# Gated cross-attention block on one core: smaller second scan group, one batch's maxima spread by matmuls, another order of the gate chain and the end

## The chip, the cores and the metric

The kernel runs on one core of a Trainium2 chip. The metric is the device time of one execution in microseconds; the time of the kernel before is the median of three runs. A core has TensorE (matmuls, PE), VectorE (DVE), ScalarE (ACT), GpSimd (POOL) and SyncE (SP), which here only issues DMAs. The engines run their own instruction streams in order and meet at semaphores.

## The reference

Sixteen batches of 256 rows and 256 columns, four heads of 64. For a batch, with x normalised over its columns as the query and ctx as key and value:

```python
ig = concat([q, k, v]) @ igate_kernel + igate_bias
fg = concat([q, k, v]) @ fgate_kernel + fgate_bias
cs = cumsum(log_sigmoid(fg))
log_D = where(ltr, cs - cs.T, -inf) + ig.T
D = exp(log_D - max(log_D))
C = (q @ k.T) / 8 * D
h = C / (max(abs(sum(C)), exp(-max(log_D))) + 1e-6) @ v
x = x + tanh(g_xattn) * layernorm_per_head(h) * outnorm_scale
x = x + tanh(g_ffn) * layernorm(x) @ sign(weight).T
```

The row maximum of log_D is a running maximum along the row of a = ig - cs, so one scan for each head and batch gives it.

## The kernel before, in words

All arithmetic is float32. A batch is handled in these pieces, each a small function for the engine that it runs on:

- `stats1` and `norm1` (VectorE) with `row_rsqrt` (ScalarE) normalise x; `turn_x` (TensorE) transposes it into `bank_x`, `copy_qT` (ScalarE) copies it to `QT`.
- `gates` (TensorE, into `bank_f`), `copy_rows`, `turn_gates`, `copy_gates` make the gate values `G` of the batch.
- The gate chain works on a *group* of batches (`GROUPS`): `gate_bias` (VectorE, writes `gf` and `gi`), `soft_forget` (ScalarE, gabs, gexp, gln), `log_forget` (VectorE), `summed_gates` (TensorE), `copy_a` (ScalarE), `running_max` (VectorE, the scan into `m_row`), `turn_cols` (TensorE), `copy_cols` (ScalarE), `max_exponent` (VectorE), `exp_floor` (ScalarE), `clamp_floor` (GpSimd).
- A batch's maxima have to stand in all 128 partitions. For batches 0 to 3 `spread_m` does this with matmuls (two calls for a batch, `ps_m` says in which bank); for the others SP writes the group's `m_row` to memory (`save_m`) and reads it back broadcast (`load_m`, into `m_all`, two buffers).
- `decay_exp(n, h)` (ScalarE, two activations) makes D of one head, `mask` (GpSimd) clears what is above the diagonal, `scores` (TensorE, `bank_a`) makes q k^T of two heads, `decay` (VectorE) multiplies, `values` (TensorE, `bank_n`) multiplies with v, which `centre_v` (GpSimd) prepared.
- `head_abs`, `squares`, `norm_square`, `head_rsqrt` (ScalarE) and `head_max`, `head_squares`, `head_z`, `head_norm` (VectorE) normalise the head; `residual_scale` and `residual_add` (GpSimd) add to X; for the last batch `last_residual` does it on VectorE.
- `stats2`, `turn2`, `copy_x2T`, `ffn` (TensorE, `bank_f`) and `final` (VectorE) make the second part; `store` (SP) writes out.

`take_x` makes a TensorE user of `bank_x` wait until the last reader of it is done. The order on each engine is written out by hand: a prologue, then a loop over n from 3 to 16 on every engine, then an end. In step n TensorE does scores of batch n, values of n - 1, turn2 and ffn of n - 3, and turn_x and gates of p = n + 8 while p is below 16. `chain(n, part)` says for which group part 0, 1 or 2 of the gate chain stands in step n. In ffn(n) TensorE also waits for `gates_copied` of batch n + 11 and for `out_done` of the batch before, since all share `bank_f`.

Of the kernel before, what the change touches and what calls it, by code (L numbers as in the profile page):

```python
# [6 lines left out]
P = 128  # L7
# [5 lines left out]
GROUPS = ((0, 3), (3, 7), (7, 11), (11, 15), (15, 16))  # L13
# [16 lines left out]
def build(nc, x, ctx, ctxT, consts_a, consts_b, out):  # L30
# [11 lines left out]
    with es:  # L42
# [82 lines left out]
        def ps_ffn(n, k):  # L125
            return (bank_a[0] if k and n == B - 1 else bank_f)[:, k * H:(k + 1) * H]
# [60 lines left out]
        def chain(n, part):  # L187

            return {3: 2, 7: 3, 9: 4}.get(n - part)
# [5 lines left out]
        def _(sp):  # L195
# [46 lines left out]
            load_k(9)
# [5 lines left out]
            load_m(4)  # L248
            load_ctx(6)
            load_m(5)  # L250
            load_x(12)
            load_k(11)
            for n in range(3, LAST):
# [10 lines left out]
                if chain(n, 1) is not None:  # L264
                    save_m(chain(n, 1))
# [76 lines left out]
        def _(dve):  # L342
# [162 lines left out]
            gate_bias(1)  # L505
            stats1(10)
            norm1(9)
            log_forget(1)
# [21 lines left out]
            for n in range(3, B + 1):  # L530
# [3 lines left out]
                if has(n - 4):  # L534
                    final(n - 4)
# [527 lines left out]
```

## Time and profile before

| | us |
|---|---|
| median of 3 runs | 190.62 (190.12 to 191.93) |
| the profiled execution | 190.05 |
| its span | 188.3 |
| TensorE busy in it | 166.2 (88%) |
| VectorE busy | 130.1 (69%) |
| ScalarE busy | 105.3 (56%) |
| GpSimd busy | 77.2 (41%) |

Busy time counts an instruction from its start to its end; matmuls overlap, so the sum of their durations is more than the engine's busy time. What stands in square brackets behind a row of the timeline is the idle time of that engine just before it, and who ended it. The granted clock of TensorE is given as a share of 2.4 GHz; 0.50 is 1.2 GHz.

### The profile page before, as it was taken

To read this page: it belongs to the slowest core of one execution; us is meant where nothing else is said; L and a number is where in the kernel's file an instruction comes from. 1 tells how busy PE (TensorE), PEld (TensorE's weight loads), DVE (VectorE), ACT (ScalarE), POOL (GpSimd) and SP (SyncE) were. 2 spreads that over 40 slices of the span, in tenths; PEclk is the share of its full clock that TensorE was granted. 3 is DMA by queue.
4 is the path that set the end of the run, shared out by engine and by line. 5 is a ranking of instruction groups with operands and counts; after the bars stand their busy time and mean duration, and the time that the engine had idled before them with its cause. 6 is when DMAs were issued, how large, how long until landed. Compare 5 with 4: busy or idle time off the path is not lost.

```text
span 188.3 us, 3703 instructions
## 1 busy us (share of the span) xinstructions
PE 166.2 (88%) x1202; PEld 133.4 (71%) x1202; DVE 130.1 (69%) x363; ACT 105.3 (56%) x360; POOL 77.2 (41%) x91
## 2 busy tenths in 40 slices
PE   7796998976997899999999799977999999999084
PEld 6464666755786667878888588864898889898063
DVE  0958559428528848787887467964799798796932
ACT  2465495633457556486865776366667767343310
POOL 3024045304234635245657361846194474355000
PEclk9999999995799969999999999996999999999969
DMA  5999960001880002548555152715151341011013
GB/s 174 354 349 362 348 197 0 3 0 49 282 284 5 0 0 100 185 128 226 159 164 176 50 155 71 183 41 171 58 164 57 117 167 59 2 56 56 0 56 111
DMA packets 19706, 24.11 MB, mean 128 GB/s; under 512 B 1332, under 2 KB 18024, under 8 KB 19688
## 3 DMA queue, kind: packets, MB, share of 16 engines
q1 hardware_dynamic: 18456, 22.67, 38.4%
q10 hardware_dynamic: 1232, 1.22, 2.1%
q8 instruction: 9, 0.15, 0.3%
q14 instruction: 9, 0.07, 0.1%
HBM read 19.64 MB, written 4.25 MB: 127 GB/s over the span
## 4 chain that ended last, share of the span: by engine, by line
PE 71%; DVE 13%; ACT 8%; issue 5%; DMA 2%; POOL 0%; DVEq 0%; ACTq 0%; POOLq 0%
PE bank_f L904 14%; PE bank_a L872 13%; PE bank_n L885 8%; PE bank_x L776 7%; PE bank_n L887 7%; PE bank_n L886 7%; PE bank_f L805 4%; PE bank_n L857 3%; DVE xn L355 2%; PE bank_f L812 2%; DMA X<-in_x 2%; ACT QT L587 2%; DVE bst L346 1%; ACT D L634 1%; PE bank_x L826 1%
## 5 line engine op out<-in xcount | busy, mean ns | idle before, releaser
L390 DVE TENSOR_TENSOR D<-bank_a,D 128x384 f32<-128x384 f32 x64 | 32.6, 551 | 25.4 <-PE bank_a L872 20.6
L290 POOL TENSOR_SCALAR_AFFINE_SELECT D<-D 128x512 f32<-128x512 f32 x32 | 20.6, 642 | 55.0 <-ACT D L634 55.0
L904 PE MATMUL bank_f<-w_ffn,x2T 128*128 128x256 f32 x124 | 33.5, 418 | 7.7 <-DVE X L439 4.7
L904 PEld LDWEIGHTS bank_f<-w_ffn,x2T 128*128 128x128 f32 x124 | 24.1, 205 | 11.5 <-issue 7.5
L872 PE MATMUL bank_a<-QT,KT 64*128 64x256 f32 (+1 forms) x256 | 30.7, 360 | 0.3 <-DVE D L390 0.3
L872 PEld LDWEIGHTS bank_a<-QT,KT 64*128 64x128 f32 x256 | 22.9, 193 | 8.2 <-issue 4.7
L281 POOL TENSOR_TENSOR V<-ctx_in,G 128x512 f32<-128x512 f32 x16 | 16.7, 1041 | 29.2 <-DMA ctx_in<-in_ctx 29.2
L885 PE MATMUL bank_n<-V,D 128*128 128x65 f32 x128 | 25.3, 280 | 0.0
L887 PE MATMUL bank_n<-V,D 128*128 128x65 f32 x128 | 25.0, 277 | 0.0
L886 PE MATMUL bank_n<-V,D 128*128 128x65 f32 x128 | 25.0, 277 | 0.0
L633 ACT ACTIVATE D<-m_all,cols 128x256 f32<-128x256 f32 x48 | 24.1, 502 | 0.1
L885 PEld LDWEIGHTS bank_n<-V,D 128*128 128x128 f32 x128 | 19.7, 192 | 5.5 <-issue 3.3
L296 POOL TENSOR_TENSOR hsc<-hn,scale_g 128x512 f32<-128x512 f32 x15 | 19.1, 1270 | 9.0 <-DVE hn L411 9.0
L886 PEld LDWEIGHTS bank_n<-V,D 128*128 128x128 f32 x128 | 19.7, 194 | 0.0
L887 PEld LDWEIGHTS bank_n<-V,D 128*128 128x128 f32 x128 | 19.7, 194 | 0.0
L301 POOL TENSOR_TENSOR X<-hsc,X 128x512 f32<-128x512 f32 x15 | 19.0, 1270 | 1.2
L634 ACT ACTIVATE D<-m_all,cols 128x128 f32<-128x128 f32 x48 | 18.6, 388 | 0.0
L659 ACT COPY x2T<-bank_x 128x512 f32<-128x512 f32 x16 | 9.3, 583 | 14.7 <-PE bank_x L776 14.6
L355 DVE TENSOR_SCALAR xn<-X,mve,rs 128x256 f32<-128x256 f32 x32 | 14.2, 485 | 3.5 <-ACT rs L582 3.5
L439 DVE SCALAR_TENSOR_TENSOR X<-bank_f,rs,X 128x256 f32<-128x256 f32 x31 | 13.5, 475 | 4.5 <-PE bank_f L904 4.4
L346 DVE BATCH_NORM_STATS2 bst<-X 128x6 f32<-128x256 f32 x32 | 11.9, 413 | 4.5 <-DMA X<-in_x 4.4
L396 DVE SCALAR_TENSOR_TENSOR nmax<-absd,floor 128x8 f32<-128x8 f32 x16 | 5.7, 357 | 11.3 <-ACT absd L639 10.9
(105 smaller groups left out, 268.2 us busy)
## 6 DMA issues: line engine op xcount, KB each, us to landing
m_all<-m_scratch SPq DMA_DIRECT2D x12, 512.0 KB, 4.3
X<-in_x SPq DMA_DIRECT2D x16, 256.0 KB, 7.5
ctx_in<-in_ctx SPq DMA_DIRECT2D x16, 256.0 KB, 6.6
out<-X SPq DMA_DIRECT2D x15, 256.0 KB, 2.3
KT<-in_ctxT SPq DMA_DIRECT2D x12, 256.0 KB, 7.7
KT<-in_ctxT ACTq DMA_DIRECT2D x4, 256.0 KB, 6.4
cb<-in_cb SPq DMA_DIRECT2D x1, 448.0 KB, 7.6
out<-X SPq DMA_DIRECT2D x2, 128.0 KB, 1.7
```

Of the source, the lines that this page charges most:

```text
L290: nc.gpsimd.affine_select(out=diag, in_=diag, compare_op=ALU.is_ge, fill=0.0, base=0, pattern=[[0, 4], [1, P]], channel_multiplier=-1).the ...
L296: nc.gpsimd.tensor_tensor(hsc[:], hn[:].rearrange("p k h d -> p k (h d)"), scale_g[:].unsqueeze(1).to_broadcast([P, NBLK, H]), ALU.mult).t ...
L301: nc.gpsimd.tensor_tensor(X[:, n], hsc[:], X[:, n], ALU.add).then_inc(x2_done, 1)
L355: nc.vector.tensor_scalar(xn[p % 2][:, k, :], X[:, p, k, :], mve[:, p, k, 0:1], rs[:, p, k:k + 1], ALU.subtract, ALU.mult).then_inc(xn_don ...
L390: nc.vector.tensor_tensor(D[n % 3][:, h, 0:DW], bank_a[h % 2][:, 0:DW], D[n % 3][:, h, 0:DW], ALU.mult).then_inc(c_done, 1)
L633: nc.scalar.activation(D[u][:, h, 0:S], m, ACT.Exp, bias=cols[:, g, 0, 0, r:r + 1], scale=-1.0)
L634: nc.scalar.activation(D[u][:, h, S:DW], m[:, P:S], ACT.Exp, bias=cols[:, g, 0, 1, r:r + 1], scale=-1.0).then_inc(d_done, 1)
L872: last = nc.tensor.matmul(bank_a[v][:, lo:hi], KT[r, n % NK, h // 2, blk * P:(blk + 1) * P], QT[r, n % NQ, h // 2, blk * P:S], start=True, ...
L885: nc.tensor.matmul(ps_num[n % 2][:, 0, h, :], D[u][:, h, 0:P], V1[:, n, 0, h, :], start=True, stop=True)
L886: nc.tensor.matmul(ps_num[n % 2][:, 1, h, :], D[u][:, h, P:S], V1[:, n, 0, h, :], start=True, stop=False)
L887: last = nc.tensor.matmul(ps_num[n % 2][:, 1, h, :], D[u][:, h, S:DW], V1[:, n, 1, h, :], start=False, stop=True)
L904: last = nc.tensor.matmul(ps_ffn(n, k), x2T[n % 2][:, c, k * P:(k + 1) * P], w_ffn[:, c, :], start=(c == 0), stop=(c == NCH - 1))
```

## The change

`GROUPS` goes from 3, 4, 4, 4, 1 batches to 3, 3, 4, 4, 2. Only batch 0's maxima are spread by matmuls; `save_m(0)`, `load_m(1)` and `load_m(2)` bring those of batches 1 and 2, `load_m(3)` those of 3. SP issues them between `load_k(7)` and `load_x(8)`. The prologue is ordered anew on all engines and has more `keep_warm` calls (matmuls on zeros whose result nobody reads). In the loop the parts of the gate chain stand elsewhere. In the end, ffn(14) and ffn(15) use other banks, and stats2(15) stands ahead of final(13).

```diff
-GROUPS = ((0, 3), (3, 7), (7, 11), (11, 15), (15, 16))
+GROUPS = ((0, 3), (3, 6), (6, 10), (10, 14), (14, 16))
...
-            return (bank_a[0] if k and n == B - 1 else bank_f)[:, k * H:(k + 1) * H]
+            bank = bank_a[0] if n == B - 2 else bank_a[1] if n == B - 1 and k == 0 else bank_f
+            return bank[:, k * H:(k + 1) * H]
...
-            return {3: 2, 7: 3, 9: 4}.get(n - part)
+            return {3: 2, 6: 3, 8: 4}.get(n - part)
...
+            load_k(7)
+            save_m(0)
+            load_m(1)
+            load_m(2)
             load_x(8)
...
             for n in range(3, LAST):
                 if n + 4 < B:
                     load_ctx(n + 4)
+                if chain(n, 1) is not None:
+                    save_m(chain(n, 1))
+                if n + 2 < B:
+                    load_m(n + 2)
                 if n >= 4:
                     store(n - 4)
-                if 6 <= n + 2 < B:
-                    load_m(n + 2)
...
             for n in range(3, B + 1):
+                if chain(n, 0) is not None:
+                    gate_bias(chain(n, 0))
                 if has(n):
                     decay(n, 0)
                     decay(n, 1)
-                if has(n - 4):
-                    final(n - 4)
-                head_norm(n - 2)
+                else:
+                    head_norm(n - 2)
+                final(n - 4) if has(n - 4) else None
+                if has(n):
+                    head_norm(n - 2)
+                if chain(n, 1) is not None:
+                    running_max(chain(n, 1))
...
-                if chain(n, 0) is not None:
-                    gate_bias(chain(n, 0))
+                if n + 9 < B:
+                    norm1(n + 9)
                 if chain(n, 2) is not None:
                     max_exponent(chain(n, 2))
-                if n + 9 < B:
-                    norm1(n + 9)
-                if chain(n, 1) is not None:
-                    running_max(chain(n, 1))
...
             stats2(B - 2)
+            stats2(B - 1)
             final(B - 3)
-            stats2(B - 1)
             final(B - 2)
...
                 values(n - 1, 2)
-                if chain(n, 1) is not None:
-                    summed_gates(chain(n, 1))
                 if has(n):
                     scores(n, 2)
                 if has(p):
                     turn_gates(p)
+                if chain(n, 1) is not None:
+                    turn_cols(chain(n, 1))
                 values(n - 1, 3)
                 ffn(n - 3)
-                if chain(n, 1) is not None:
-                    turn_cols(chain(n, 1))
+                if chain(n, 0) is not None:
+                    summed_gates(chain(n, 0))
+            pe.wait_ge(hn_done, B - 1)
+            keep_warm(2, bank_n[0][:, 1, :])
             turn2(B - 2)
+            keep_warm(1, bank_n[0][:, 1, :])
             ffn(B - 2)
             turn2(B - 1)
+            keep_warm(1, bank_n[0][:, 1, :])
             ffn(B - 1)
```

On VectorE the start of step 3, before; gf and gi are gate_bias(2), D the decay products of batch 3, hn head_norm(1):

```order
71 L467 TENSOR_SCALAR w_ffn<-w_neg,tanh_g 128x512
72 L390 TENSOR_TENSOR D<-bank_a,D 128x384 x2
73 L411 TENSOR_TENSOR hn<-bank_n,hrs 128x512
74 L346 BN_STATS bst<-X 128x6 x2
75 L349 BN_AGGR mve<-bst 128x2 x2
76 L429 BN_STATS bst<-X 128x6 x2
77 L432 BN_AGGR mve<-bst 128x2 x2
78 L390 TENSOR_TENSOR D<-bank_a,D 128x384 x2
79 L362 TENSOR_TENSOR gf<-G,ca 128x32
80 L362 TENSOR_TENSOR gi<-G,ca 128x32
```

And the same place in the changed kernel:

```order
71 L470 TENSOR_SCALAR w_ffn<-w_neg,tanh_g 128x512
72 L365 TENSOR_TENSOR gf<-G,ca 128x32
73 L365 TENSOR_TENSOR gi<-G,ca 128x32
74 L393 TENSOR_TENSOR D<-bank_a,D 128x384 x2
75 L414 TENSOR_TENSOR hn<-bank_n,hrs 128x512
76 L349 BN_STATS bst<-X 128x6 x2
```

gf and gi moved from behind the four products of the step to ahead of them.

On TensorE the last part of the program, before; L904 is ffn, L776 turn2:

```order
385 L904 MATMUL bank_f<-w_ffn,x2T 128x256 x4
386 L776 MATMUL bank_x<-ca,X 128x128 x4
387 L904 MATMUL bank_f<-w_ffn,x2T 128x256 x4
388 L776 MATMUL bank_x<-ca,X 128x128 x4
389 L904 MATMUL bank_f<-w_ffn,x2T 128x256 x2
390 L904 MATMUL bank_a<-w_ffn,x2T 128x256 x2
```

And in the changed kernel, where L905 is ffn, L786 turn2 and L865 keep_warm:

```order
384 L905 MATMUL bank_f<-w_ffn,x2T 128x256 x4
385 L865 MATMUL bank_n<-warm_in 128x256 x2
386 L786 MATMUL bank_x<-ca,X 128x128 x4
387 L865 MATMUL bank_n<-warm_in 128x256
388 L905 MATMUL bank_a<-w_ffn,x2T 128x256 x4
389 L786 MATMUL bank_x<-ca,X 128x128 x4
390 L865 MATMUL bank_n<-warm_in 128x256
391 L905 MATMUL bank_a<-w_ffn,x2T 128x256 x2
392 L905 MATMUL bank_f<-w_ffn,x2T 128x256 x2
```

ffn(14) went from bank_f to bank_a, the first half of ffn(15) too, and its second half stands in bank_f.

On TensorE in the prologue, before, from turn_cols(0) (L840) on; L857 is spread_m, L805 gates, L776 turn_x, L812 turn_gates, L872 scores:

```order
31 L840 MATMUL bank_n<-ca,m_row 128x12 x2
32 L857 MATMUL bank_n<-m_row,ca 128x256 x2
33 L805 MATMUL bank_f<-QT,ca 32x256 x2
34 L805 MATMUL bank_f<-KT,wk 32x256 x2
35 L857 MATMUL bank_n<-m_row,ca 128x256 x2
36 L776 MATMUL bank_x<-ca,xn 128x128 x4
37 L812 MATMUL bank_f<-ca,rows 128x12 x2
38 L857 MATMUL bank_n<-m_row,ca 128x256 x2
39 L805 MATMUL bank_f<-QT,ca 32x256 x2
40 L805 MATMUL bank_f<-KT,wk 32x256 x2
41 L872 MATMUL bank_a<-QT,KT 128x256 x2
42 L872 MATMUL bank_a<-QT,KT 128x128 x2
```

And in the changed kernel, where L858 is spread_m, L786 turn_x, L822 turn_gates, L865 keep_warm, L815 gates, L873 scores:

```order
30 L850 MATMUL bank_n<-ca,m_row 128x12 x2
31 L858 MATMUL bank_n<-m_row,ca 128x256 x2
32 L786 MATMUL bank_x<-ca,xn 128x128 x4
33 L858 MATMUL bank_n<-m_row,ca 128x256 x2
34 L822 MATMUL bank_f<-ca,rows 128x12 x2
35 L865 MATMUL bank_n<-warm_in 128x256
36 L815 MATMUL bank_f<-QT,ca 32x256 x2
37 L815 MATMUL bank_f<-KT,wk 32x256 x2
38 L786 MATMUL bank_x<-ca,xn 128x128 x4
39 L865 MATMUL bank_n<-warm_in 128x256
40 L822 MATMUL bank_f<-ca,rows 128x12 x2
41 L873 MATMUL bank_a<-QT,KT 128x256 x2
```

Two spread_m calls stay, those of batch 0; the third, of batch 1, is gone, and keep_warm stands between the others.

## Rows read from the trace of the kernel before

**Rows 1.** Busy time of each engine by stretch, with instructions, granted clock, DMA share, GB/s.
```profile
17.30:57.30 40.00, 35.76 (x266) 27.61 (x266) 23.37 (x69) 21.73 (x79) 12.37 (x15) 0.91 0.47 152
57.30:173.60 116.30, 109.93 (x829) 91.96 (x829) 89.00 (x234) 72.75 (x243) 61.23 (x66) 0.97 0.34 103
173.60:188.30 14.70, 6.69 (x25) 4.91 (x23) 7.68 (x23) 2.55 (x10) 0.00 (x0) 0.88 0.16 54
43.00:49.80 6.80, 5.77 (x26) 4.88 (x26) 5.97 (x16) 1.83 (x7) 3.25 (x3) 0.53 0.40 130
```

**Rows 2.** Timeline of TensorE: start, length, line, operation, count; L872 scores, L904 ffn.
```profile
66.36 3.61 PE L904 MATMUL bank_f<-w_ffn,x2T 128*128 128x256 f32 x8 [1.18 <-issue]
...
88.56 0.92 PE L872 MATMUL bank_a<-QT,KT 64*128 64x256 f32 x8
...
97.00 0.92 PE L872 MATMUL bank_a<-QT,KT 64*128 64x256 f32 x8
...
104.91 1.97 PE L904 MATMUL bank_f<-w_ffn,x2T 128*128 128x256 f32 x8 [1.17 <-issue]
106.81 0.92 PE L872 MATMUL bank_a<-QT,KT 64*128 64x256 f32 x8
...
122.24 0.92 PE L872 MATMUL bank_a<-QT,KT 64*128 64x256 f32 x8
...
128.27 1.01 PE L826 MATMUL bank_x<-cb,logf 128*4 128x256 f32 x2 [2.56 <-ACT x2T L659]
...
134.69 0.92 PE L872 MATMUL bank_a<-QT,KT 64*128 64x256 f32 x8
```

**Rows 3.** Timeline of all engines in step 7, gate_bias(3) and soft_forget(3).
```profile
103.45 0.18 DVE L362 TENSOR_TENSOR gf<-G,ca 128x32 f32<-128x32 f32 x1
...
103.66 0.23 ACT L601 ACTIVATE gabs<-gf 128x32 f32<-128x32 f32 x1 [1.72 <-DVE gf L362]
```

**Rows 4.** Timeline of all engines in step 9, gate_bias(4) beside residual_add.
```profile
120.61 1.26 POOL L301 TENSOR_TENSOR X<-hsc,X 128x512 f32<-128x512 f32 x1
120.68 1.21 DVE L362 TENSOR_TENSOR gf<-G,ca 128x8 f32<-128x8 f32 x1
```

**Rows 5.** Timelines of TensorE and VectorE in step 5, ffn(2) and head_z(4).
```profile
86.68 1.95 PE L904 MATMUL bank_f<-w_ffn,x2T 128*128 128x256 f32 x8
...
88.74 0.17 DVE L406 SCALAR_TENSOR_TENSOR zed<-ssq,nsq 128x8 f32<-128x8 f32 x1
```

**Rows 6.** Timeline of TensorE in the prologue: spread_m, turn_gates, turn_cols(1).
```profile
39.62 1.13 PE L857 MATMUL bank_n<-m_row,ca 128*128 128x256 f32 x4
41.84 0.61 PE L812 MATMUL bank_f<-ca,rows 128*128 128x12 f32 x4 [1.08 <-ACT rows L592]
44.03 0.36 PE L840 MATMUL bank_x<-ca,a_row 16*128 16x16 f32 x2 [1.58 <-DVE m_row L377]
```

**Rows 7.** Timeline of SP: save_m(1), load_m(4); then landing times of all load_m.
```profile
43.95 0.35 SPq L210 DMA_DIRECT2D m_scratch<-m_row  x1
45.41 0.35 SPq L216 DMA_DIRECT2D m_all<-m_scratch  x1
...
DMA to landing us min/median/max: 3.7/4.3/6.8
```

**Rows 8.** Timeline of all engines in the end.
```profile
176.39 0.69 DVE L423 TENSOR_TENSOR X<-hsc,X 128x512 f32<-128x512 f32 x1
177.00 0.74 DVE L429 BATCH_NORM_STATS2 bst<-X 128x6 f32<-128x256 f32 x2
...
178.89 3.50 PE L904 MATMUL bank_f<-w_ffn,x2T 128*128 128x256 f32 x8 [4.68 <-DVE X L439]
...
182.19 0.79 PE L776 MATMUL bank_x<-ca,X 128*128 128x128 f32 x4
183.01 0.58 ACT L659 COPY x2T<-bank_x 128x512 f32<-128x512 f32 x1 [4.58 <-PE bank_x L776]
...
185.69 0.48 DVE L439 SCALAR_TENSOR_TENSOR X<-bank_a,rs,X 128x256 f32<-128x256 f32 x1 [0.31 <-PE bank_a L904]
```

More of the change, by code:

```diff
@@ L480, in _ @@
             norm1(3)
+            stats1(5)
+            norm1(4)
             gate_bias(0)
-            stats1(5)
+            stats1(6)
             log_forget(0)
-            norm1(4)
-            stats1(6)
             norm1(5)
@@ L488, in _ @@
             norm1(6)
+            stats1(7)
             tanh_half(0)
-            stats1(7)
             decay(0, 0)
             decay(0, 1)
-            max_exponent(0)
-            norm1(7)
             stats1(8)
+            gate_bias(1)
             decay(0, 2)
             decay(0, 3)
-            norm1(8)
-            tanh_half(1)
-            stats1(9)
+            norm1(7)
+            log_forget(1)
+            max_exponent(0)
             decay(1, 0)
             decay(1, 1)
[L505 to L508, printed above, removed]
+            norm1(8)
+            running_max(1)
             decay(1, 2)
             decay(1, 3)
+            stats1(9)
+            stats1(10)
+            tanh_half(1)
             head_max(0)
@@ L513, in _ @@
             head_z(0)
-            running_max(1)
-            norm1(10)
+            norm1(9)
             head_norm(0)
@@ L519, in _ @@
             decay(2, 1)
-            stats1(11)
+            norm1(10)
             weight_signs()
-            max_exponent(1)
             decay(2, 2)
             decay(2, 3)
+            stats1(11)
+            max_exponent(1)
             head_max(1)
@@ L756, in _ @@
                     copy_gates(p)
+                if chain(n, 1) is not None:
+                    copy_cols(chain(n, 1))
                 if n + 1 < B:
                     decay_exp(n + 1, 3)
+                if n == B:
+                    copy_x2T(n - 3)
                 head_abs(n - 1)
@@ L920, in _ @@
             turn_x(0)
-            keep_warm(1)
+            keep_warm(1, bank_n[0][:, 1, :])
             gates(0)
@@ L931, in _ @@
             turn_gates(2)
+            turn_x(4)
             gates(3)
             summed_gates(0)
-            turn_x(4)
             turn_gates(3)
+            keep_warm(1)
             gates(4)
             scores(0, 0)
+            turn_cols(0)
+            spread_m(0)
             turn_x(5)
+            spread_m(2)
             turn_gates(4)
-            turn_cols(0)
-            spread_m(0, 0)
+            keep_warm(1)
             gates(5)
-            spread_m(0, 2)
             turn_x(6)
+            keep_warm(1)
             turn_gates(5)
-            spread_m(1, 0)
+            scores(0, 2)
             gates(6)
-            scores(0, 2)
-            spread_m(1, 2)
+            keep_warm(2)
             turn_gates(6)
@@ L954, in _ @@
             scores(1, 0)
-            gates(7)
-            spread_m(2, 0)
             values(0, 0)
             values(0, 1)
-            turn_x(8)
-            turn_gates(7)
+            gates(7)
+            summed_gates(1)
             scores(1, 2)
             values(0, 2)
+            turn_gates(7)
+            turn_x(8)
+            values(0, 3)
             gates(8)
-            values(0, 3)
-            summed_gates(1)
-            spread_m(2, 2)
+            turn_cols(1)
+            keep_warm(1)
             turn_gates(8)
-            turn_cols(1)
             scores(2, 0)
```

137 lines of the change are left out of this document (62 added, 75 removed).

## The prediction

> **What bounds the kernel now.** I read the busy time by stretch first. A "step" n is one pass of the loop over n on TensorE; it begins with scores(n, 0). In [rows 1] the span has three parts: a prologue up to scores(3, 0) at 57.28, steps 3 to 16 up to the end of ffn(13) at 173.6, and an end of 14.7 us. In the steps TensorE is busy 109.93 of 116.30 us, VectorE 89.00 and ScalarE 72.75: TensorE bounds them. In the prologue TensorE shows 35.76 of 40.00 us behind 17.3, but at a granted clock of 0.91. In the end it shows 6.69 of 14.70: there a dependence chain decides.
>
> Next the timeline of TensorE, for the length of each step. An ordinary step with a new batch p = n + 8 is 97.00 - 88.56 = 8.44 us [rows 2]. Steps that carry a part of a gate chain are longer: step 7 is 106.81 - 97.00 = 9.81 us with no matmul more than step 6, and step 10 is 134.69 - 122.24 = 12.45 us. In steps 3, 7 and 10 TensorE stands idle ahead of one block: 1.18 us ahead of ffn(0) at 66.36, 1.17 us ahead of ffn(4) at 104.91, 2.56 us ahead of summed_gates(4) at 128.27 [rows 2]. ffn(0) then takes 3.61 us where 1.78 is usual (86.68 to the next scores at 88.56, less the overlap), which is half clock.
>
> What holds them is read from VectorE and ScalarE [rows 3]. At 103.66 gabs of soft_forget had waited 1.72 us for gf of gate_bias(3), which stood on VectorE behind all four decay products of the step. Behind soft_forget on ScalarE stands copy_gates, and ffn waits for gates_copied. In step 9 gf comes at 120.68 and takes 1.21 us [rows 4]; the same wait makes ScalarE late, and copy_x2T, for which summed_gates(4) waits, comes late in step 10.
>
> **The change part by part.** The profiled execution took 190.05 us with a span of 188.3; the three timed runs have a median of 190.62, 0.6 above it. I sum against 190.05.
>
> 1. *Gate chain.* gate_bias goes to the head of its step (3, 6, 8 for groups 2, 3, 4; group 4 one step earlier), summed_gates from the middle of the next step to the end of its own, running_max and turn_cols into the middle of the next. With gf ready at the head, soft_forget waits for nothing. Gone: step 3 1.18 + (3.61 - 1.78) = 3.0; step 7 1.2; step 10 12.45 less 6.85 (a step without p) and less 1.5 for its chain matmuls = 4.1. Together -8.3. The chain matmuls themselves stay.
>  New waits: (a) summed_gates now stands behind ffn(n - 3), while log_forget stands behind head_z(n - 1) on VectorE. In an ordinary step ffn starts at 86.68 and head_z at 88.74 [rows 5], so logf is ready about 2.2 to 2.3 us after ffn starts, and ffn is over after 1.8: 0.5 us, three times, +1.5. Behind the waiting matmul stands scores(n + 1, 0), so it is paid in full. (b) Group 2 is now batches 6 to 9, so load_m(6) stands in step 4 and is wanted at the head of step 5. running_max(2) ends about 4.1 us into step 4 (the products begin 0.9 us in, then 1.0 + 0.9 + 0.7 + 0.7). From the end of the scan to the issue of the broadcast is 1.5 us (43.92 to 45.41) and its landing takes 3.7 to 4.3 [rows 7]: 9.3 to 9.9 us into a step that lasts 8.8, so 0.5 to 1.1 into step 5. ScalarE comes to decay_exp(6, 0) 0.7 us into it and has 0.5 us to spare ahead of turn2: 0 to 1.5, I take +0.3. (c) turn_cols(4) in step 9 stands 4.25 us in and needs a scan that ends 4.0 to 5.9 us in: 0 to 1.6, +0.5. Net of part 1: -8.3 + 2.3 = -6.0.
>  The scan now stands where the GpSimd residual starts. [Rows 4] show what that can cost: gf, 8 elements a partition, took 1.21 us and ended with the GpSimd addition beside it, against 0.18 in [rows 3]. The Trainium skill, SBUF — State Buffer, section "SBUF: two separate sides", says that a VectorE operation with two SBUF inputs and a GpSimd operation share one port pair under an exclusive lock, so that the later one waits for the whole of the other. By that rule every moved scan could wait 1.3 us; the row agrees with the rule, which is why (b) and (c) reach to 1.5 and 1.6.
>
> 2. *End.* Now final(13) waits for rs and stands behind stats2(14) on VectorE; ffn(14) shares bank_f with ffn(13) and waits 4.68 us for it, then runs 3.50 us at half clock [rows 8]; turn2(15), ready since X at 176.39 + 0.69 = 177.08, starts at 182.19. After the change ffn(14) has bank_a[0] and runs ahead of 177.1. turn2(15) then runs at 177.1 to 177.7. VectorE does stats2(14) from 177.08 to 178.0 (the row at 177.00, and two short ones behind it), ScalarE its rsqrt (0.45 us) and then copy_x2T(15) to 179.05 (0.58). ffn(15, 0) in bank_a[1] to 180.0; ffn(15, 1) needs final(13), two products of 0.48 us on VectorE behind stats2(15), 178.9 to 179.8, and ends at 181.0. The last product 181.0 to 181.5. Now it ends at 185.69 + 0.48 = 186.17: -4.7. At half clock in both halves of ffn(15) it would be -3.1. The two keep_warm pieces ahead of turn2(14) and ffn(14) (0.9 and 0.5 us) lie in TensorE's wait for X(15).
>
> 3. *Prologue.* Removed: spread_m for batches 1 to 3, six calls of four matmul instructions, 1.07 us a call to the next start at full clock (0.27 an instruction; [rows 6] shows one, whose modelled end lies 0.06 later): -6.4. Their maxima now come by save_m and load_m: 1.5 + 3.7 to 4.3 us behind the scan. Scan 0 ends near 18.4 us, so m of batch 1 is there at about 24.2, and ScalarE, which begins with it at about 26.2, does not wait: 0. SP stands in the wait for scan 0 and holds back load_x(8) and all behind it, some 6 to 9 us; x8 then lands near 26, where stats1(8) is wanted: 0 to +1.3, taken in the wait below. Group 1's chain (now batches 3 to 5) runs some 8 us earlier and no longer holds TensorE: the idle 1.08 us ahead of 41.84 and 1.58 us ahead of 44.03 [rows 6] go, -2.7, and with them the half clock from 43.0 to 49.8, which costs 5.77 x 0.47 = 2.7 us [rows 1]. Added: six keep_warm pieces of 0.53, half of them on the path: +1.6. New waits, found by walking the new order with the durations of before: turn_x(7) for norm1(7), now behind stats1(8) and all of decay(0): +1.5; turn_x(9) for norm1(9), behind head_z(0), which waits for norm_square(0) behind two more operations on ScalarE: +2.8, with half a spell of half clock, +1.3. Sum -4.6; I take -4.5. The walk itself puts scores(3, 0) at 51.5, -5.8. From below 0 bounds the gain (the chain of the other engines rules), from above 13.3: 6.4 of spreads, the 4.2 us in which TensorE is idle and the 2.7 of half clock [rows 1].
>  In step 3 turn_x(11) waits for w_neg as before; VectorE reaches it with a little more ahead of it, and log_forget(2) later: +0.3.
>
> Sum: 190.05 - 6.0 - 4.7 - 4.5 + 0.3 = **175.2 us**.
>
> The edits to ps_ffn and to the memset of m_row (half its 0.5 us, on GpSimd ahead of anything wanted) cost nothing beyond this. centre_v(4) ahead of mask(1, 2) waits for load_ctx(4), which comes by about 32 where the mask is wanted at 34: 0.
>
> **The rivals.**
> A. *The chain's waits come back elsewhere.* For it: (a), (b), (c) at their upper ends, by the lock of [rows 4]: 3 x 1.0 + 1.5 + 1.6 = 6.1 in place of 2.3, each followed by the half clock as at 66.36 (1.8 once): 175.2 + 5.6 = 180.8, some half of it 178. Against: ScalarE and VectorE have 0.6 us or more to spare in each step.
> B. *The prologue gains nothing.* VectorE's order is heavier ahead of norm1(7) and norm1(9), and the idle spells bring the clock down twice: 175.2 + 4.5 = 179.7. For it: VectorE has 23.37 us busy in 40 with many waits between engines; against: 6.4 us of matmuls are gone.
> C. *Slower: the clock stays at half through the prologue.* Without the spreads TensorE has more gaps. It has about 25 us of work between 18 and 51 us; at 1.2 GHz, as at 43.0 to 49.8 [rows 1], that is 50, less some 8 us of gaps that it fills: +17, 192.5. It decides only if the clock falls near 20 us and never comes back; a single spell costs 2.7. Against: 0.91 is granted in the prologue [rows 1] with gaps of 1.6 us [rows 6], and keep_warm fills most.
> D. *The end keeps its length*, as TensorE is cold or VectorE late: 175.2 + 4.7 = 179.9.
>
> **How the numbers follow.** Forecast (172 to 178) 0.64, A 0.14, B 0.12, D 0.04, C 0.03, and 0.03 for a mix near 190. The range leaves out C, the mix and little of the others: 171.5 to 181. About 1% is what can be told from no change: faster 0.94, same 0.03, slower 0.03.
>
> **What would show it.** Steps 3, 7 and 10 without an idle piece over 0.6 us ahead of ffn or summed_gates, and gabs with no wait for gf; a wait of about 0.5 us for logf ahead of the chain matmuls in steps 3, 6 and 8; scores(3, 0) near 52.8; decay_exp(1, 0) without a wait for its broadcast; the end from ffn(13) to the last record 10.0 us, with turn2(15) right behind X(15). Wrong would be: a granted clock near 0.5 for more than 8 us, ScalarE waiting over 1.5 us for m_all, or TensorE waiting over 4 us in all for xn in the prologue.

## The result, and the profile after

| | before | after |
|---|---|---|
| median, us | 190.37 (4 executions) | 195.25 (4 executions, 192.76 to 196.95) |
| span of the profiled execution | 188.3 | 193.9 |
| mean granted clock in it | 0.955 | 0.886 |
| lost by it, (1 - clock) x span | 8.5 | 22.1 |

The ratio is 1.024, 95% interval 1.018 to 1.030. Executions of one kernel differ by how often the clock falls in them, and a ratio compares only those of each kernel near its fastest, so that a median can lie some us above what the ratio gives. The change made the kernel slower, by 2.4%, clear of no change; 175.2 was forecast, 181 was the upper end. The last row of the table says where to look: the span without what the clock took is 179.8 us before and 171.8 after. That figure is an estimate, and it takes off too much, since a faster TensorE waits more for the others: the changed kernel with its two waits filled (e3 below), at full clock throughout, has a span of 175.6 us.

The granted clock in the page of the kernel after, in tenths, in 40 equal slices of 4.85 us:

```profile
PEclk9999998599655555999995599999999999999999
```

Busy time by stretch, columns as in [rows 1]. The first three lines are prologue, steps and end, the last three are the stretches in which the clock was down:

```profile
17.30:60.25 42.95, 37.89 (x255) 28.77 (x252) 23.16 (x64) 22.10 (x76) 13.01 (x15) 0.80 0.47 150
60.25:184.00 123.75, 119.53 (x830) 99.66 (x830) 90.63 (x233) 72.76 (x244) 62.38 (x66) 0.89 0.33 108
184.00:193.90 9.90, 6.73 (x33) 4.96 (x31) 7.29 (x22) 2.65 (x10) 0.00 (x0) 1.00 0.24 79
30.50:40.50 10.00, 8.98 (x52) 6.42 (x52) 4.63 (x12) 4.64 (x16) 2.63 (x4) 0.66 0.41 131
49.50:77.50 28.00, 27.60 (x128) 21.28 (x128) 15.09 (x42) 12.02 (x43) 10.97 (x12) 0.51 0.20 67
101.00:111.50 10.50, 10.50 (x43) 7.62 (x43) 4.70 (x17) 4.60 (x18) 4.79 (x5) 0.51 0.25 76
```

The end is 9.90 us, as forecast (10.0). The prologue ends at 60.25 in place of 57.28, and in the 28 us from 49.5 on the granted clock is 0.51, that is 1.2 GHz for 27.3 us, while TensorE's busy time is 27.60: it hardly waits there, it only computes at half speed. What came just ahead of each stretch, from TensorE's timeline:

```profile
31.52 0.66 PE L786 MATMUL bank_x<-ca,xn 128*128 128x128 f32 x4 [2.40 <-DVE xn L358]
47.82 0.66 PE L786 MATMUL bank_x<-ca,xn 128*128 128x128 f32 x4 [2.28 <-DVE xn L358]
60.25 1.65 PE L873 MATMUL bank_a<-QT,KT 64*128 64x256 f32 x8
72.89 3.72 PE L905 MATMUL bank_f<-w_ffn,x2T 128*128 128x256 f32 x8
100.45 0.63 PE L786 MATMUL bank_x<-ca,X 128*128 128x128 f32 x4 [1.50 <-ACT QT L592]
112.26 0.92 PE L873 MATMUL bank_a<-QT,KT 64*128 64x256 f32 x8
129.84 0.60 PE L836 MATMUL bank_x<-cb,logf 128*8 128x256 f32 x2 [1.77 <-DVE logf L372]
```

turn_x(7) waited 2.40 us, turn_x(9) 2.28, turn2 of step 6 1.50, and the clock fell behind each of the three. The 1.77 us ahead of summed_gates(4) brought no fall in this execution. scores(3, 0) takes 1.65 us, and 0.92 once the clock is back. The long stretch ends right behind ffn(0) (72.89, four float32 matmuls; these rows count each as two instructions).

Behind the 2.40 us stand two things, seen in the timelines of SP (its queue), VectorE and GpSimd:

```profile
11.24 0.66 SPq L202 DMA_DIRECT2D KT<-in_ctxT  x1
19.50 0.39 SPq L211 DMA_DIRECT2D m_scratch<-m_row  x1
21.76 0.43 SPq L198 DMA_DIRECT2D X<-in_x  x1
27.88 0.75 DVE L349 BATCH_NORM_STATS2 bst<-X 128x6 f32<-128x256 f32 x2 [1.71 <-DMA X<-in_x]
28.72 1.04 POOL L284 TENSOR_TENSOR V<-ctx_in,G 128x512 f32<-128x512 f32 x1 [1.40 <-DMA ctx_in<-in_ctx]
28.76 1.03 DVE L365 TENSOR_TENSOR gf<-G,ca 128x24 f32<-128x24 f32 x1
30.75 0.72 DVE L358 TENSOR_SCALAR xn<-X,mve,rs 128x256 f32<-128x256 f32 x2
```

SP waits for the scan from 11.9 to 19.5; x of batch 8 lands at 27.88, stats1(8) has waited 1.71 for it; gf takes 1.03 beside the GpSimd product. norm1(7) stands behind all of that.

### The profile page after: what moved, and what is told of

It is laid out like the page before. It is cut to its first block, busy times and chain, and to the rows that moved or that the text cites. A ratio compares the mean times of both kernels' runs of the same rounds, so it can differ in the third digit from the quotient of the medians.

```text
span 193.9 us, 3695 instructions
## 1 busy us (share of the span) xinstructions
PE 178.1 (92%) x1198; PEld 142.6 (74%) x1198; DVE 133.1 (69%) x363; ACT 106.4 (55%) x360; POOL 78.7 (41%) x91
## 3 DMA queue, kind: packets, MB, share of 16 engines
q10 hardware_dynamic: 1232, 1.22, 2.0%
## 4 chain that ended last, share of the span: by engine, by line
PE 68%; DMA 11%; DVE 11%; issue 4%; ACT 3%; SPq 2%; DVEq 0%; ACTq 0%
PE bank_a L873 12%; PE bank_f L905 12%; PE bank_n L884 9%; DMA X<-in_x 7%; PE bank_n L885 7%; PE bank_n L886 7%; PE bank_x L786 6%; PE bank_f L815 4%; DVE xn L358 3%; PE bank_f L822 3%; DMA m_all<-m_scratch 2%; DMA m_scratch<-m_row 2%; PE bank_a L905 2%; PE bank_x L836 2%; DVE D L393 1%
## 5 line engine op out<-in xcount | busy, mean ns | idle before, releaser
L873 PE MATMUL bank_a<-QT,KT 64*128 64x256 f32 (+1 forms) x256 | 32.9, 380 | 0.1
L905 PE MATMUL bank_f<-w_ffn,x2T 128*128 128x256 f32 x116 | 31.8, 422 | 0.0
L638 ACT ACTIVATE D<-m_all,cols 128x256 f32<-128x256 f32 x60 | 30.2, 503 | 2.0 <-DMA m_all<-m_scratch 1.8
L873 PEld LDWEIGHTS bank_a<-QT,KT 64*128 64x128 f32 x256 | 24.3, 205 | 8.7 <-issue 5.4
L884 PE MATMUL bank_n<-V,D 128*128 128x65 f32 x128 | 27.5, 300 | 0.0
L886 PE MATMUL bank_n<-V,D 128*128 128x65 f32 x128 | 27.2, 297 | 0.0
L885 PE MATMUL bank_n<-V,D 128*128 128x65 f32 x128 | 27.2, 297 | 0.0
L884 PEld LDWEIGHTS bank_n<-V,D 128*128 128x128 f32 x128 | 21.6, 211 | 5.9 <-issue 3.9
L905 PEld LDWEIGHTS bank_f<-w_ffn,x2T 128*128 128x128 f32 x116 | 23.2, 211 | 3.0
L299 POOL TENSOR_TENSOR hsc<-hn,scale_g 128x512 f32<-128x512 f32 x15 | 20.2, 1344 | 8.9 <-DVE hn L414 8.8
L639 ACT ACTIVATE D<-m_all,cols 128x128 f32<-128x128 f32 x60 | 23.3, 388 | 0.0
L885 PEld LDWEIGHTS bank_n<-V,D 128*128 128x128 f32 x128 | 21.9, 214 | 0.0
L886 PEld LDWEIGHTS bank_n<-V,D 128*128 128x128 f32 x128 | 21.9, 214 | 0.0
L349 DVE BATCH_NORM_STATS2 bst<-X 128x6 f32<-128x256 f32 x32 | 11.9, 411 | 7.0 <-DMA X<-in_x 7.0
L786 PE MATMUL bank_x<-ca,xn 128*128 128x128 f32 x56 | 10.0, 304 | 6.3 <-DVE xn L358 5.9
L865 PE MATMUL bank_n<-warm_in 128*128 128x256 f32 x38 | 12.7, 460 | 1.1 <-POOL warm_in L277 1.1
```

The costliest lines, as they stand in the source:

```text
L299: nc.gpsimd.tensor_tensor(hsc[:], hn[:].rearrange("p k h d -> p k (h d)"), scale_g[:].unsqueeze(1).to_broadcast([P, NBLK, H]), ALU.mult).t ...
L638: nc.scalar.activation(D[u][:, h, 0:S], m, ACT.Exp, bias=cols[:, g, 0, 0, r:r + 1], scale=-1.0)
L639: nc.scalar.activation(D[u][:, h, S:DW], m[:, P:S], ACT.Exp, bias=cols[:, g, 0, 1, r:r + 1], scale=-1.0).then_inc(d_done, 1)
L786: last = nc.tensor.transpose(dst[:, c * S + k * P:c * S + (k + 1) * P], src[:, k, c * P:(c + 1) * P], ident)
L873: last = nc.tensor.matmul(bank_a[v][:, lo:hi], KT[r, n % NK, h // 2, blk * P:(blk + 1) * P], QT[r, n % NQ, h // 2, blk * P:S], start=True, ...
L884: nc.tensor.matmul(ps_num[n % 2][:, 0, h, :], D[u][:, h, 0:P], V1[:, n, 0, h, :], start=True, stop=True)
```

## The experiments

Each is compared with the kernel before on its own chip. "Lost" is (1 - clock) x span of the profiled execution, and the stretches of half clock are read from windows of half a microsecond between 18 and 140 us. Lost and half clock belong to the profiled execution (190.28 us in e1, 183.95 in e4, 190.79 in e9) and not to the median. "None" stands where there is no ratio.

| kernel | median us | ratio to before, 95% | lost | half clock |
|---|---|---|---|---|
| before | 190.4 to 192.3 | 1 | 8.5 | 42.5-49.5, 66.5-70, 128-131.5 |
| after | 195.25 | 1.024 (1.018 to 1.030) | 22.1 | 32.5-40, 49.5-77.5, 101-111.5 |
| e1_end | 186.71 | 0.979 (0.968 to 0.990) | 11.9 | 43.5-51, 67.5-71.5, 105-109, 129-139.5 |
| e2_chain | 184.12 | 0.968 (0.959 to 0.977) | 3.4 | 45.5-49.5 |
| e3_fill | 178.54 | 0.937 (0.929 to 0.945) | 0 | none |
| e4_x8_early | 189.65 | none | 10.2 | 41.5-48.5, 113-127 |
| e5_fill9 | 186.86 | 0.984 (0.972 to 0.996) | 10.4 | 31-42, 92.5-103 |
| e6_fill_behind | 188.81 | 0.982 (0.954 to 1.009) | 6.8 | 47-51, 91.5-102 |
| e7_fill_scan_logf | 176.05 | none | 0 | none |
| e12_repeat (the same kernel) | 174.88 | 0.915 (0.906 to 0.924) | 0 | none |
| e8_old_prologue | 177.92 | 0.939 (0.937 to 0.942) | 0 | none |
| e9_fill_mid | 193.73 | 1.012 (1.007 to 1.018) | 15.5 | 31.5-39, 48.5-62.5, 96.5-107 |
| e10_no_idle | 191.99 | 1.011 (1.004 to 1.018) | 18.8 | 45.5-73.5, 97-107.5 |
| e11_best | 185.12 | 0.961 (0.948 to 0.974) | 13.7 | 45.5-73.5 |

**e1_end: the new end alone.** before with the new banks, orders and fillings of the end; copy_x2T(13) on ScalarE and head_norm(14) on VectorE are moved with them.

```diff
-            return (bank_a[0] if k and n == B - 1 else bank_f)[:, k * H:(k + 1) * H]
+            bank = bank_a[0] if n == B - 2 else bank_a[1] if n == B - 1 and k == 0 else bank_f
...
             stats2(B - 2)
+            stats2(B - 1)
             final(B - 3)
-            stats2(B - 1)
```

> The kernel before with only the end changed (banks of ffn(14) and ffn(15), stats2(15) ahead of final(13), keep_warm pieces, copy_x2T(13) and head_norm(14) moved). In the profile of the whole change the stretch from the end of ffn(13) to the last record is 9.9 us (184.0 to 193.9), where before it was 14.7. If the end's gain stands by itself, this kernel takes 190.4 - 4.8 = 185.6 us, and its end is 9.9 us long. The rival, that the end was only short because TensorE came to it at full clock after a long busy stretch of the changed loop, gives an end of 12 us or more and 188 or above.

It took 186.71 against 190.66 on the same chip: -4.0, where -4.7 was forecast. From the end of ffn(13)'s last row to the last record its profile has 9.75 us, where before has 14.54 and the change 9.76 (read so; the 14.70 and 9.90 of the stretches begin a little ahead), so the end by itself is worth 4.8. The profiled execution took 190.28 us all the same: the loop has one more stretch of half clock (105 to 109) and a longer one (129 to 139.5). The wait of 4.68 us ahead of ffn(14) [rows 8] is now:

```profile
180.66 1.99 PE L913 MATMUL bank_a<-w_ffn,x2T 128*128 128x256 f32 x8 [0.24 <-ACT x2T L663]
183.77 1.13 PE L913 MATMUL bank_a<-w_ffn,x2T 128*128 128x256 f32 x4 [0.24 <-ACT x2T L663]
```

**e2_chain: only the moves of the gate chain in the loop** (and of norm1, on VectorE), with the groups, the prologue and the end of before.

```diff
             for n in range(3, B + 1):
+                if chain(n, 0) is not None:
+                    gate_bias(chain(n, 0))
                 if has(n):
                     decay(n, 0)
...
                 values(n - 1, 3)
                 ffn(n - 3)
+                if chain(n, 0) is not None:
+                    summed_gates(chain(n, 0))
```

> The kernel before, with its own groups, prologue and end, and only the parts of the gate chain and norm1 moved within the loop's steps as in the change. Clock theory: the moves take 8.3 us of waits and half clock out of steps 3, 7 and 10 and put up to 1.8 us into each of the three steps that end with summed_gates: 190.4 - 8.3 + 3 = 185 us, granted clock above 0.96. Rival (the moved chain is itself what made the change slow, by the wait for logf, the scan beside GpSimd and norm1 ahead of max_exponent): 190 us or more, with the clock at 0.5 for 8 us or more somewhere in steps 3 to 10.

184.12 against 190.66: -6.5, forecast -6.0. In the profiles steps 3 to 16 take 110.2 us in place of 116.5, so -6.3 is in the loop, and at full clock throughout; two stretches of half clock (3.4 us of cost) are part of what went. The idle pieces of [rows 2] in steps 3, 7 and 10 are gone; in their place stand 0.43, 0.98 and 0.86 us for logf, 2.3 in all. So neither of these two parts made the kernel slower, and what is left is the third, the prologue with the groups: 195.25 - 190.37 + 4.0 + 6.5 puts some 15 us on it (an estimate, which takes the parts as additive), where the forecast had -4.2 for it.

**e3_fill: the change with work in its two idle pieces.**

```diff
             turn_gates(6)
-
+            keep_warm(5)
             turn_x(7)
...
             scores(2, 0)
+            keep_warm(5)
             turn_x(9)
```

> The changed kernel with ten more keep_warm matmuls on zeros, five ahead of turn_x(7) and five ahead of turn_x(9), where TensorE stood idle for 2.40 and 2.28 us. Each is about 0.5 us. Clock theory (idle time there lets the granted clock fall to 1.2 GHz, and it stays down for 8 and 27 us): the clock stays at 1.0 through the prologue and step 3, scores(3, 0) comes near 55 in place of 60.25, step 3 lasts about 10 us in place of 17.75, and the time is 195.3 - 13 = 182 us. Rival (TensorE is slow there for want of work done by others, the clock only follows): the fillers add to the work, 195 to 197 us.

178.54, ratio 0.937: the filling (two calls of five matmuls whose result nobody reads) makes the kernel 16.7 us faster than the change. TensorE's timeline in the prologue (each row counts a float32 matmul as two instructions):

```profile
28.82 2.40 PE L865 MATMUL bank_n<-warm_in 128*128 128x256 f32 x10
31.46 0.66 PE L786 MATMUL bank_x<-ca,xn 128*128 128x128 f32 x4 [0.24 <-DVE xn L358]
...
42.24 2.42 PE L865 MATMUL bank_n<-warm_in 128*128 128x256 f32 x10
44.59 0.66 PE L786 MATMUL bank_x<-ca,xn 128*128 128x128 f32 x4
```

Its busy time by stretch, in the three stretches where the change had lost its clock:

```profile
30.50:40.50 10.00, 9.53 (x85) 7.25 (x83) 7.62 (x23) 6.13 (x21) 3.30 (x5) 1.00 0.46 142
49.50:77.50 28.00, 25.38 (x208) 20.34 (x207) 23.68 (x70) 19.30 (x65) 12.22 (x13) 1.00 0.37 124
101.00:111.50 10.50, 8.84 (x62) 7.40 (x61) 8.55 (x22) 6.51 (x26) 6.70 (x8) 1.00 0.54 171
```

In the same 28 us (the second line) 208 matmul instructions run where 128 ran, and TensorE is less busy for it: 25.38. Of four executions three had a clock of 1.00 and took 177.8 to 179.0 us, one had 0.936 and took 188.99.

**e4_x8_early: the late load.** SP issues load_x(8) and load_ctx(3) ahead of save_m(0) instead of behind load_m(2).

> The changed kernel with load_x(8) and load_ctx(3) issued ahead of save_m(0) in place of behind the two load_m. In the changed kernel SP stood in the wait for the first scan from 11.9 to 19.5 us, x of batch 8 landed at 27.85, and stats1(8), gate_bias(1), decay(0, 2), norm1(7) and turn_x(7) came late in turn. If that queue is the cause of the first spell of half clock, the 2.40 us idle ahead of turn_x(7) shrink to about 0.7, the clock stays up from 30 to 39, and the time falls by 3 to 5 us to 191. If the wait only moves to c of batch 3 or norm1(7)'s place behind decay(0) is what counts, the idle piece stays above 1.5 us and the time within 1% of 195.3.

The wait ahead of turn_x(7) is gone and with it the first stretch; the profiled execution took 183.95 us. The 2.28 us ahead of turn_x(9) stayed and cost only 7 us of half clock here (41.5 to 48.5). A stretch of 14 us came in another place, right behind a wait that the change has too:

```profile
111.80 0.60 PE L836 MATMUL bank_x<-cb,logf 128*8 128x256 f32 x2 [1.76 <-DVE logf L372]
```

In the change the same wait (1.77 at 129.84) and in e3 (1.76 at 111.60) brought no fall. The other executions took 187.41, 191.89 and 198.62 us, with clocks of 0.917, 0.892 and 0.861. So SP's order is one cause of the first stretch, and by itself no cure.

**e5_fill9 and e6_fill_behind: which filling, and where.** e5 has only the filling ahead of turn_x(9). e6 has both, but one line later, behind turn_x(7) and behind turn_x(9).

> Of the two fillings of five matmuls that gave 178.54 us, only the one ahead of turn_x(9). Theory (each idle piece of some 2.3 us may bring TensorE down to 1.2 GHz, and each spell is lost by itself): the spell behind turn_x(7), 32 to 39 us in the profile of the change, stays and costs about 3 us; scores(3, 0) near 55 to 56, 180 to 184 us. Rival (one spell makes the next one, so that without the first filling nothing is won): scores(3, 0) near 59 or 60, 190 us and more.

> The same ten matmuls as in the version with both fillings, but behind turn_x(7) and turn_x(9), so that the idle time ahead of these two stays and TensorE only gets more work. Theory (the idle time is what brings the clock down): half clock for long stretches as in the change, the filling is paid on top, 194 to 201 us. Rival (the amount of matmul work is what the clock follows, wherever it lies): as with the fillings ahead, 178 to 183 us plus at most 2.8 for the work now on the path.

e5: 186.86. turn_x(7) waited 3.45 us:

```profile
32.54 1.11 PE L786 MATMUL bank_x<-ca,xn 128*128 128x128 f32 x4 [3.45 <-DVE xn L358]
```

The clock was at half from 31 to 42 and not between 42 and 90: the second stretch is no consequence of the first, and the filling ahead of turn_x(9) takes it away by itself, in this profile. scores(3, 0) came at 57.84, two us later than I expected.

e6 is against my theory, which wanted 194 to 201 and got 188.81 (184.67 to 194.22). TensorE's timeline has the idle pieces, as in the change:

```profile
30.97 0.66 PE L786 MATMUL bank_x<-ca,xn 128*128 128x128 f32 x4 [1.85 <-DVE xn L358]
31.47 2.32 PE L865 MATMUL bank_n<-warm_in 128*128 128x256 f32 x10
...
46.26 0.66 PE L786 MATMUL bank_x<-ca,xn 128*128 128x128 f32 x4 [2.28 <-DVE xn L358]
46.76 4.01 PE L865 MATMUL bank_n<-warm_in 128*128 128x256 f32 x10
```

Behind the first the clock did not fall at all, behind the second it was back at 51 (the 4.01 us of filling show that it was down). In the change the same 2.28 us stood ahead of 27.3 us of half clock. e9, below, had a similar first wait (1.94 us) with nothing behind it, and fell from 31.5 to 39. So the idle time is not the whole cause: with matmuls put just behind it the long stretch did not come. That holds for all four executions of e6, which by (1 - clock) x span lost 3.5 to 11.9 us, less than the 13.7 of the long stretch alone; the change lost 17 to 22 in all of its four. That these matmuls also kept the clock from falling behind turn_x(7) rests on one profile, and the same wait differs between executions (last section).

**e9_fill_mid: filling where TensorE has no idle time.** Five filling matmuls ahead of scores(3, 0), in the middle of the long stretch.

> The change with five filling matmuls ahead of scores(3, 0), that is in the middle of the long stretch of half clock (49.8 to 76.5 us in its profile), and none ahead of turn_x(7) and turn_x(9). In that stretch TensorE has no idle time already, so this can't help by filling a gap. Theory (only long matmuls without a pause bring the clock back; in the change those of ffn(0) do it at 76.5): the stretch ends at about 63 to 66 instead of 76.5, which gives back some 5 us and costs 2.2 to 4.4 of filling: 190 to 193.5 us, scores(4, 0) near 73 to 75. Rival (the stretch has a length of its own, whatever TensorE does): it ends near 76 again, and the filling is paid: 197 to 200 us.

Its busy time in the stretch of half clock:

```profile
48.50:62.50 14.00, 14.00 (x64) 10.87 (x64) 8.73 (x22) 6.36 (x23) 5.89 (x7) 0.51 0.20 65
```

And TensorE's timeline around the filling:

```profile
58.75 0.87 PE L822 MATMUL bank_f<-ca,rows 128*128 128x12 f32 x4
59.47 3.88 PE L865 MATMUL bank_n<-warm_in 128*128 128x256 f32 x10
63.28 0.92 PE L873 MATMUL bank_a<-QT,KT 64*128 64x256 f32 x8
```

The stretch was 14 us in place of 27: it ended at 62.5, within the filling, and scores(4, 0) came at 73.4 instead of 78.0 (73 to 75 expected by the theory). The kernel's own work from 48.5 to 59, with TensorE busy all the time, had not ended it. That five matmuls did is what this one profile shows; in the change, e10 and e11, without them, it was 27.3 us long each time. The time is 193.73, 0.2 above the theory's upper end and well below the rival's 197; a wait of 1.47 us in step 6 was followed by half clock from 96.5 to 107.

**e10_no_idle: no added matmuls, other orders.** The SP order of e4, and on VectorE norm1(7) ahead of stats1(8) and norm1(9) right behind stats1(9); on ScalarE row_rsqrt(9) ahead of head_abs(0) and norm_square(0) ahead of decay_exp(2, 2).

> The change without any added matmul, but with the two causes of its idle pieces taken away: SP issues load_x(8) and load_ctx(3) ahead of save_m(0), VectorE does norm1(7) ahead of stats1(8) and norm1(9) right behind stats1(9). Theory (the idle time ahead of turn_x(7) and turn_x(9) is what costs the clock): both waits under 0.7 us, no spell of half clock ahead of 70 us, scores(3, 0) near 51.5 to 52.5; 178 to 181 us, with one spell in the loop behind a wait of 1.5 or 1.8 us up to 184. Rival (without idle time, but also without the dense filling, the clock falls all the same): 186 us and more.

TensorE's timeline:

```profile
41.13 0.66 PE L786 MATMUL bank_x<-ca,xn 128*128 128x128 f32 x4 [0.53 <-DVE xn L358]
...
45.29 0.41 PE L815 MATMUL bank_f<-QT,ca 128*32 128x256 f32 x2 [2.21 <-ACT QT L592]
46.47 1.65 PE L873 MATMUL bank_a<-QT,KT 64*128 64x256 f32 x8 [0.54 <-DVE D L393]
```

A miss, at 191.99 us, in the range of the rival (186 and more): turn_x(9) waits only 0.53, but the idle time has moved behind the values of batch 1, to 2.21 us ahead of gates(9), which needs ScalarE's copy of QT behind decay_exp and the head's work. The clock was down from 45.5 to 73.5, again until ffn(0). The run doesn't test a prologue without idle time, since there was none to be had by these moves: VectorE and ScalarE together are late there, and only matmuls fill the place.

**e7_fill_scan_logf, twice: the best version.** e3_fill, and in the loop of VectorE the chain's pieces ahead of the work that holds them.

```diff
+                if chain(n, 1) is not None:
+                    running_max(chain(n, 1))
                 final(n - 4) if has(n - 4) else None
                 if has(n):
                     head_norm(n - 2)
-                if chain(n, 1) is not None:
-                    running_max(chain(n, 1))
...
+                if chain(n, 0) is not None:
+                    log_forget(chain(n, 0))
                 head_max(n - 1)
                 head_squares(n - 1)
                 head_z(n - 1)
-                if chain(n, 0) is not None:
-                    log_forget(chain(n, 0))
```

> Both fillings ahead, and on VectorE running_max ahead of final and head_norm, log_forget ahead of head_max. Theory (with the clock held, what is left in the loop is the late broadcast of batch 6 and logf behind head_z, .38, .38 and 1.76 us): two to three us less than the 178.54 of the version with the fillings alone, 175.5 to 176.5. Rival (the scan and logf then run beside the GpSimd operations and make head_norm and head_max late instead): 178 to 179.5.

> The version with both fillings and the two moves on VectorE once more, to compare it with the one above on the same chip: 173.8 to 174.6 us where the clock holds, 177.5 where it falls once. Theory: at least two executions in four without a fall. Rival (the clock falls in most of them): median above 177.

In eight executions the clock held five times, with 173.8 to 175.4 us, and fell in three, with 177.5 to 179.3. The ratio of the second job is 0.915 (0.906 to 0.924), the lowest of all, beside 0.937 for e3. All three waits for logf are gone, the last of them as this row of TensorE's timeline shows (no brackets behind it):

```profile
108.02 0.60 PE L836 MATMUL bank_x<-cb,logf 128*8 128x256 f32 x2
```

Gone is also most of the wait for batch 6's maxima on ScalarE (1.31 us in e3): step 5 takes 8.44 us in place of 9.60, step 8 8.03 in place of 9.85.

**e8_old_prologue: before's prologue and groups, filled,** with the new order in the loop and the new end.

> The prologue, the groups and the 24 spreading matmuls of before with five filling matmuls ahead of turn_cols(1), and the new loop order and the new end. Theory (at full clock the new prologue is worth 4.5 us by itself): 179.5 to 181, 2 to 4 us behind the version of the change with its two fillings and a little less with the new VectorE order. Rival (the new prologue's gain is all in the clock, and the old one with its idle filled is as good): 177 to 178.5. scores(3, 0) tells: near 56.7 by the first, near 54 by the second.

177.92, the rival's time, but not by its reason. scores(3, 0) is at 55.84, against 52.57 in e3: at the same clock the new prologue is worth 3.3 us, near the theory's. But e3 is no faster in the end (178.54): steps 3 to 16 take 113.3 us there and 109.9 here, so the new groups give the 3.3 us back in the loop; e7 wins most of that again. This kernel has all of the spreading matmuls and one filling, and its clock was 1.00 in four executions of four, where e3 has two fillings and held in three of four.

**e11_best: less filling.** The orders of e10 and the two moves of e7, with two filling matmuls ahead of turn_x(9).

> The orders of the run without added matmuls, the two moves on VectorE in the loop (running_max ahead of final and head_norm, log_forget ahead of head_max), and two filling matmuls ahead of turn_x(9). Theory: as the version with ten filling matmuls and these two moves, 174 us at full clock, less the filling and w_neg's wait as far as they were on the path: 172 to 174. Rival (less filling lets the clock fall in some executions): a run or two near 177 to 180.

185.12, a miss for the theory (172 to 174) and for its rival (177 to 180). Two matmuls are not enough: gates(9) still waits 1.90 us for ScalarE, and the clock is down from 45.5 to 73.5. What it gains on e10 lies in the loop, where the wait ahead of turn2 in step 6 is 0.98 us in place of 1.49 and no half clock follows.

## Why the prediction was wrong

**The step that failed** is in the prologue: "turn_x(9) for norm1(9) ... +2.8, with half a spell of half clock, +1.3". The wait was foreseen (2.28 us measured; 2.40 for turn_x(7), forecast 1.5), its price was not: 1.3 us were forecast for the half clock behind turn_x(9), and 13.7 came. The 1.3 us was half of the one fall that [rows 1] show. The profiled execution lost 22.1 us: by the clock in windows of half a microsecond 3.4 behind turn_x(7), 13.7 behind turn_x(9) and 5.1 in step 6. e3 takes away no wait's cause and none of the change's work, and gives back 16.7 us; that the clock made the difference between 178.5 and 195.3 is shown. By part, in the profiled executions:

| part | forecast | the change | e3, at full clock |
|---|---|---|---|
| prologue, to scores(3, 0) | -4.5 | +3.0 (57.28 to 60.25) | -4.7 (52.57) |
| steps 3 to 16 | -6.0 + 0.3 | +7.4 | -3.2 |
| end, behind ffn(13) | -4.7 | -4.8 | -4.8 |
| span | -14.9 | +5.6 | -12.7 |

The rows of e3 that bound its parts:

```profile
52.57 0.92 PE L873 MATMUL bank_a<-QT,KT 64*128 64x256 f32 x8
...
163.95 1.95 PE L905 MATMUL bank_f<-w_ffn,x2T 128*128 128x256 f32 x8
```

So with the clock held and the two waits filled, the prologue and the end had the forecast sizes, and the loop was 2.5 us short of it.

**Rival B is what came,** and at a far higher price. It said that "the idle spells bring the clock down twice" by VectorE's order ahead of norm1(7) and norm1(9); both stretches of the prologue begin at these two waits. It priced them at 4.5 us, as if they ended with the prologue. The second went on for 17 us of step 3 (60.25 to 77). The third stretch, in step 6, is no part of B.

**Rival C's condition** did not come: it wanted a clock that "falls near 20 us and never comes back; a single spell costs 2.7", and the first fall was behind 31.5. That its price, 192.5 (175.2 + 17 is 192.2), was near the time measured is luck, at a chance of 0.03. But the 2.7 failed with the step above: I took the length of a spell from one example, as if it were a constant. That example stood in a prologue that still had its spreading matmuls, and one call of them (four instructions) stands at its end:

```profile
48.20 1.70 PE L857 MATMUL bank_n<-m_row,ca 128*128 128x256 f32 x4
```

The change removed them as -6.4 us of work. They have the shape of keep_warm's matmuls (128 x 256), and in e6 and e9 the stretch of half clock ended at such matmuls. Whether the spreads did the same in the kernel before is not shown: no run adds them to the new prologue, and two things speak against it. In the long stretch of the change a block of the same shape and count did not bring the clock back, which came 17 us later; and in e4 the stretch ended at 48.4 with no row of that shape (128*128, 128x256) in it, its last rows being these:

```profile
57.65 2.02 PE L914 MATMUL bank_x<-w_sgn,cb 128*128 128x256 f32 x4
...
46.85 1.65 PE L873 MATMUL bank_a<-QT,KT 64*128 64x256 f32 x8
48.43 0.61 PE L822 MATMUL bank_f<-ca,rows 128*128 128x12 f32 x4
```

The first is of the change, the other two are of e4. The text also named "a granted clock near 0.5 for more than 8 us" and "TensorE waiting over 4 us in all for xn in the prologue" as what would be wrong: both came (27.3 us; 4.68 us). The second was no good sign, since the forecast itself had 1.5 + 2.8 = 4.3 us there.

The Trainium skill, TensorE: Matmul & The Clock Gate, section "HAM oscillation — how this bites in real kernels", says of a kernel whose TensorE waits for a DMA behind each group of matmuls that every such wait brings it back to the low clock, so that the transition is paid once for every group. The waits here are for other engines. The traces agree as far as where falls begin (2.40, 2.28 and 1.50 us of waiting ahead of the three). They differ in that the same wait of 1.5 or 1.8 us has a fall behind it in one execution and none in another, and the price ran from nothing to 13.7 us.

**The other terms,** by the runs in which the clock held:

| term | forecast | measured |
|---|---|---|
| gate chain | -6.0 | -6.5 with the old groups (e2) |
| end | -4.7 | -4.0 in the time (e1); 14.7 to 9.90 us in the change |
| scores(3, 0) | 52.8 | 52.57 in e3, 60.25 in the change |
| (a) waits for logf | 3 x 0.5 | 0.38, 0.38, 1.76 (e3) |
| (b) maxima of batch 6 | 0.3 | ScalarE 1.31, step 5 1.2 longer than in e7 |
| (c) turn_cols(4) | 0.5 | 0 |
| step 6, turn2 behind QT's copy | not seen | 1.46 |

The new waits in the loop sum to 5.2 us (2.5 + 1.2 + 0 + 1.5) where 2.3 stood; 175.2 + 2.9 is 178.1, and e3 took 178.5. So rival A held in a small part: in its places (a), (b) and (c) stand 3.7 us, 1.4 above the forecast, a quarter of A's 5.6; the other 1.5 stand in step 6, where no term was. What A's upper ends rested on [rows 4] came back as well: gf took 1.03 us at 28.76, beside a GpSimd product. Rival D did not come: the end has its new length, 9.7 to 9.8 us, in every run that has it (9.76 in the change).

**The profile's other signs** were as the text said: no idle piece over 0.6 us for gf in steps 3, 7 and 10, and decay_exp(1, 0) without a wait. ScalarE's waits for m_all in the loop of the change were 1.22 and 0.57 us. Since TensorE at half speed is late itself, the waits for logf in steps 3 and 6 of the change read as zero, and the third as 1.77.

## What to carry to other kernels

A fall of TensorE's clock has no fixed price: by (1 - clock) x its length the one in the prologue of before cost 3.4 us (2.7 of busy time), those of the changed kernel 3.4, 13.7 and 5.1, so a change that leaves a wait of 2 us ahead of TensorE and takes matmuls away around it has both outcomes in its range. Filling such a wait is the cheap trial: ten added matmuls saved 16.7 us, where reordering took one wait away and left the other (e4) or moved it (e10). And (1 - clock) x span, compared first, showed in one line that the rest of the span was shorter while the time was 5 us longer; by how much it says only roughly (8 us, and 12.7 in e3).

## What was not expected of the hardware

- TensorE stayed at 1.2 GHz for 27.3 of the 28 us from 49.5 to 77.5, with a busy time of 27.60 and no wait over 0.40 us. The stretch was as long in e10 and e11 (45.5 to 73.5), and ended right behind ffn(0) in all three; in e9 it ended within the filling, after 14 us. The first stretch of the change (32.5 to 40) and that of e4 (41.5 to 48.5) ended without ffn or filling. What ends one stays open.
- The same wait has different consequences. 1.76 us for logf: none in e3, 14 us of half clock in e4 (rows at 111.60 and 111.80). 1.46 us in step 6: none in e3; 1.45 and 1.47 us with 10.5 us in e5 and e9. Why one and not another stays open. No run varied the length of a wait by itself.
- The kernel before moves in the same way: 188.25 to 195.62 us in 19 executions on one chip, with clocks from 0.964 to 0.929.
